# Norms of layer 0's second attention: root, small constant and inversion through logarithm and exponential on ScalarE

### What does this kernel compute?

```python
def _kernel(x):
    return jax.nn.silu(x) + 0.5
...
q = _kernel(q)
ks = _kernel(ks)
q = q / (jnp.linalg.norm(q, axis=-1, keepdims=True) + 1e-06)
ks = ks / (jnp.linalg.norm(ks, axis=-1, keepdims=True) + 1e-06)
...
states = jnp.einsum('kbhnd,kbhne->kbhde', ks, vs)
state = jnp.prod(states, axis=0)
out = jnp.einsum('bhnd,bhde->bhne', q.astype(jnp.float32), state)
...
out = (out - mu) * jax.lax.rsqrt(var + 1e-05) * ln_g + ln_b
out = out @ Wo.T + bo
```

### Which lines change?

ScalarE now does what VectorE did on the norms beside the scaling. Square root is an exponential of half the logarithm, then comes a logarithm with 1e-6 as its bias, and an exponential with scale -1. The two blocks' activations are laid between each other, with `drain` where one reads what another has just written, and the table with both functions is asked for by hand ahead of the first logarithm. The constant is set once by GpSimd.

```diff
@@ block.gpsimd
+            nc.gpsimd.memset(tiny[:], 1e-6).then_inc(tiny_set, 1)
@@ block.scalar
-            def roots(u, m):
+            def log_square(u, m):
                 act.wait_ge(squared, u + 1)
-                nc.scalar.activation(norm[m][:], norm[m][:], ACT.Sqrt).then_inc(rooted, 1)
+                nc.scalar.activation(norm[m][:], norm[m][:], ACT.Ln)
+
+            def root(m):
+                nc.scalar.activation(norm[m][:], norm[m][:], ACT.Exp, scale=0.5)
+
+            def log_norm(m):
+                nc.scalar.activation(norm[m][:], norm[m][:], ACT.Ln, bias=tiny[:])
+
+            def invert(m):
+                nc.scalar.activation(norm[m][:], norm[m][:], ACT.Exp, scale=-1.0).then_inc(rooted, 1)
...
+                if a is not None:
+                    nc.scalar.preload_act_table_set("natural_log_exp_and_others")
+                    log_square(a, 0)
                 if b is not None:
                     keep_out(b, 0)
+                if a is not None:
+                    act.drain()
+                    root(0)
+                if b is not None:
                     keep_out(b + 1, 1)
                 if a is not None:
-                    roots(a, 0)
-                    roots(a + 1, 1)
+                    log_square(a + 1, 1)
+                    act.drain()
+                    log_norm(0)
+                    root(1)
+                    act.drain()
+                    invert(0)
+                    log_norm(1)
+                    act.drain()
+                    invert(1)
                 if following is not None:
                     keep_x(following, 0)
                     keep_x(following + 1, 1)
@@ block.vector
             def scale(u, m):
                 dve.wait_ge(rooted, u + 1)
-                nc.vector.tensor_scalar(norm[m][:], norm[m][:], 1e-6, None, ALU.add)
-                dve.drain()
-                nc.vector.reciprocal(norm[m][:], norm[m][:])
-                dve.drain()
                 heads = a[m][:].rearrange("p t (h d) -> p (t h) d", d=HD)
```

More of the change, by code:

```diff
@@ L1757, in l0_attn_b @@
         norm = s.two("norm", [P, TPB * QK // HD])
-        minus = s.sb("minus", [P, TPB])
+        minus, tiny = s.sb("minus", [P, TPB]), s.sb("tiny", [P, 1])
         qt, state, half_state = s.two("qt", [P, SEQ]), s.two("state", [P, P]), s.two("half_state", [P, P])
@@ L1773, in l0_attn_b @@
         turned_o, ont_ready, y_ready, done = s.sem("turned_o"), s.sem("ont_ready"), s.sem("y_ready"), s.sem("done")
-        bias_added = s.sem("bias_added")
+        bias_added, tiny_set = s.sem("bias_added"), s.sem("tiny_set")
         block = s.block()
@@ L1910, in _ @@
             act.wait_ge(loaded, 16 * len(names))
+            act.wait_ge(tiny_set, 1)
             act.sem_inc(done, 2)
```

### What did one profiled run look like?

The page is one execution under the profiler, slowest core; times in us unless marked ns, Lnnn a source line. Parts: engine busy times, 40 slices in busy tenths (PEclk is TensorE's granted clock), DMA queues, the critical chain, the costliest instruction groups (busy, mean ns, idle before and its releaser), DMA issues. The chain is left out here.

```text
span 4754.2 us, 71326 instructions
## 1 busy us (share of the span) xinstructions
PE 3469.8 (73%) x20906; PEld 2258.9 (48%) x20906; DVE 3138.3 (66%) x6279; ACT 2383.3 (50%) x4522; POOL 2137.2 (45%) x2042
## 2 busy tenths in 40 slices
PE   7766657588883569995547888759974878767786
PEld 5666447533332423333412322336653658645586
DVE  4511770279995278784248999877867766666665
ACT  4444434565551348873335655437653645544355
POOL 0065126479992335552338888601232126400364
PEclk9888769799996779996768988869986879988798
DMA  2012001245550333220234444200000001100112
GB/s 90 22 42 74 8 28 44 86 79 92 90 96 18 84 92 87 86 62 7 74 97 71 74 73 74 49 21 1 1 3 3 0 31 41 67 10 0 35 40 81
DMA packets 224083, 241.75 MB, mean 51 GB/s; under 512 B 39131, under 2 KB 171072, under 8 KB 222000
## 3 DMA queue, kind: packets, MB, share of 16 engines
q1 hardware_dynamic: 201520, 192.59, 17.4%
q0 software_dynamic: 22272, 45.66, 3.2%
HBM read 174.53 MB, written 62.72 MB: 50 GB/s over the span
## 5 line engine op out<-in xcount | busy, mean ns | idle before, releaser
L2594 PE MATMUL s_l_attn_a_y_ps<-XN,c_ident 128*128 128x512 f32 x1024 | 561.5, 656 | 103.3 <-POOL XN L2612 83.0
L2687 DVE TENSOR_TENSOR_SCAN s_l_attn_a_h<-s_l_attn_a_da,XN 128x512 f32<-128x512 f32 x512 | 609.5, 1211 | 39.3 <-ACT s_l_attn_a_da L2602 29.7
L2602 ACT ACTIVATE s_l_attn_a_da<-s_l_attn_a_delta,s_l_attn_a_a 128x510 f32<-128x510 f32 x512 | 343.7, 685 | 309.8 <-DVE s_l_attn_a_h L2687 306.2
L1205 POOL DMA_INDIRECT XNT<-rows_x,s_l_ffn_ffn_from_row x284 | 279.2, 983 | 400.8 <-DVE s_l_ffn_ffn_to_row L1067 315.5
L1079 DVE COPY s_l_ffn_ffn_xt<-s_l_ffn_ffn_turned 128x128 f32<-128x128 f32 x284 | 79.8, 291 | 536.3 <-PE s_l_ffn_ffn_turned L1280 231.2
L1210 POOL DMA_INDIRECT rows_y<-PICK,s_l_ffn_ffn_to_row x284 | 298.5, 1051 | 272.8 <-ACT PICK L1151 213.7
L1291 PE MATMUL s_l_ffn_ffn_up<-s_l_ffn_ffn_xt,s_l_ffn_ffn_own_w 128*128 128x128 f32 x2272 | 328.9, 291 | 108.4 <-DVE s_l_ffn_ffn_xt L1079 101.4
L2594 PEld LDWEIGHTS s_l_attn_a_y_ps<-XN,c_ident 128*128 128x128 f32 x1024 | 180.6, 199 | 427.0 <-POOL XN L2612 309.8
L4550 DVE TENSOR_REDUCE s_l_attn_b_top<-s_l_attn_b_m_ps 128x2 f32<-128x512 f32 x512 | 320.8, 684 | 75.9 <-PE s_l_attn_b_m_ps L4267 74.3
L1301 PE MATMUL s_l_ffn_ffn_down<-down,s_l_ffn_ffn_hid 128*128 x2272 | 320.4, 287 | 67.5 <-DVE s_l_ffn_ffn_hid L1093 50.6
L2612 POOL TENSOR_TENSOR XN<-s_l_attn_a_h,s_l_attn_a_more_c_rows 128x512 f32<-128x512 f32 x256 | 334.1, 1320 | 54.7 <-DVE s_l_attn_a_h L2687 37.5
(11 more groups left out here) (735 smaller groups left out, 8406.5 us busy)
## 6 DMA issues: line engine op xcount, KB each, us to landing
LOG<-s_l_attn_a_c_kept SPq DMA_DIRECT2D x128, 256.0 KB, 4.1
s_l_attn_a_more_c_rows<-s_l_attn_a_c_kept SPq DMA_DIRECT2D x128, 256.0 KB, 4.1
s_l_attn_a_b_rows<-s_l_attn_a_c_kept SPq DMA_DIRECT2D x192, 64.0 KB, 3.5
s_l_attn_b_qr<-s_l_attn_b_q_rows SPq DMA_DIRECT2D x64, 144.0 KB
s_l_attn_b_kr<-s_l_attn_b_k_rows SPq DMA_DIRECT2D x64, 144.0 KB
rows_x<-XN SPq DMA_DIRECT2D x8, 1024.0 KB, 3.9
XN<-rows_y SPq DMA_DIRECT2D x16, 512.0 KB, 4.5
XNT<-rows_y SPq DMA_DIRECT2D x16, 512.0 KB, 7.6
```

The lines of the kernel that those rows point to most:

```text
L1205: nc.gpsimd.indirect_dma_start(xin[j % RING], None, k.rows_x[:, :], bass.IndirectOffsetOnAxis(from_row[:, j:j + 1], 0)).then_inc(gathered[ ...
L2594: last = self.nc.tensor.matmul(self.y_ps[:, i, :], self.k.ident[:], self.hc[n % 2][:, i, :], start=(n == 0 and not begun), stop=(n == NST ...
L2602: self.nc.scalar.activation(self.da_half(g, n, i)[:, :, 1:], self.delta[par][:, i, :].rearrange("p (b t) -> p b t", b=BPG)[:, :, 1:], ACT. ...
L2687: self.nc.vector.tensor_tensor_scan(self.h[n % 2][:, i, :], self.da_half(g, n, i).rearrange("p b t -> p (b t)"), self.u[n % 2][:, i, :], 0 ...
```

### What were the times without the change?

| what | before |
|---|---|
| time, median of 3 runs | 4753.77 us (4751.62 to 4761.18) |
| the profiled execution's own time | 4756.07 us |
| its span | 4754.2 us |
| mean granted clock of TensorE, share of full speed | 0.863 |
| PE busy | 3469.8 us (73%) |
| DVE busy | 3138.3 us (66%) |
| ACT busy | 2383.3 us (50%) |
| POOL busy | 2137.2 us (45%) |
| roots (L1881), first to last start | 512.5 to 633.4 us, 16 of 266 to 283 ns |
| table loads: before the roots (L1881), before silu (L1873) | 8 and 8, 1283 ns each |

### Faster or slower?

Run time went up by 0.82%.

The changed kernel took 4793.5 us (8 runs, 4789.9 to 4798.05) against 4752.7 us (8 runs, 4746.82 to 4761.37): ratio 1.0082, 95% interval 1.0071 to 1.0093, so 41 us or 0.8% slower.

What follows compares the result with a forecast made beforehand. The prediction took each pair to be held by TensorE's projection of the following pair, waiting for ScalarE's copy of x. Seven pairs at 1.85 us, 13 us, led to 4767 us, 0.28% slower, range 4756 to 4783.

Steps and rivals of the forecast that it cites:

- What holds the pair: In each of eight block pairs, TensorE projects the following pair before turning scaled rows, so ScalarE's copy of x sets the pace.
- What ScalarE gains in front of the copy: Six more small activations per pair, 1.4 us, plus four drains, delay ScalarE's copy of x by 1.7 to 2.0 us.
- VectorE's saving is worth nothing: The addition and reciprocal taken off VectorE, 0.75 us per block, only save time in which it then waits for TensorE.
- Seven pairs have a following one: 7 x 1.85 us is 13 us: In the stage, each pair with a following one was to lose 1.85 us, 13 us in all.
- that change of places: On ScalarE, the table load for the roots only swaps places with the two output copies; loads stay two per pair.
- some 1 to 2 us a pair: Case against the range's upper end: TensorE idles longer and its clock stays low longer, 1 to 2 us a pair.
- The last pair's half microsecond: The stage's last pair, with no following pair to project, may win half a microsecond.
- Only there can the time change: Only the stage's eight block pairs, about 17.2 us each and 138 us of the span, can change in time.

### Why was the prediction wrong?

The stage is layer 0's second attention, from the first matmul of its layer norm to the start of the next stage's, taken to within half a microsecond.

**What holds the pair: right.** The prediction said that TensorE's list, with the projection of the following pair ahead of the turning of the scaled rows, ties each pair to ScalarE's copy of x. Moving only that copy in the changed kernel ahead of the last six of the pair's eight logarithms and exponentials brought the stage from 184.7 to 163.1 us, with the same ScalarE work in it.

**What ScalarE gains in front of the copy: right.** The added activations and drains were put at 1.7 to 2.0 us a pair, and the copy came 1.95 us later after the second square. The prediction priced all six additions alike; the logarithm that adds the small constant takes 0.37 us and the others 0.28, which did not matter.

**VectorE's saving is worth nothing: right.** With the addition and reciprocal left out of the kernel before, and nothing added, VectorE was busy for 15.1 us less, waited 15.4 us more for TensorE, and the stage took 159.1 us, between the two values of the kernel before (158.5 and 161.2).

**"Seven pairs have a following one: 7 x 1.85 us is 13 us": the step that failed.** It priced a pair by the delay of the copy alone. The stage grew by 23.5 us (24.7 us in a second pair of traces), pairs from about 17.2 to 20.5 us. The difference is TensorE's clock. The late copy left TensorE idle for 0.80 us in each pair (0.44 before), and the output copies behind the early table load for 2.09 us (0.24 before); the prediction had put that change of places at nothing. The projection then ran for its whole length at a granted clock of 0.50, which is the 1.2 GHz level: its first two matmuls took 2.08 us, its second two 1.91, where 1.12 and 1.02 us are their times at 2.4 GHz. In the kernel before it was mostly the first two alone that were slow. The prediction had this as "some 1 to 2 us a pair" against the upper end of its range, and outside the sum. It belongs in the sum, since it follows from the same change of ScalarE's list. When matmuls without use filled the gaps of the changed kernel, with ScalarE's chain as late as before, the clock stayed at 1.00 over the projection, a pair took 17.94 us in place of 20.5 and the stage 166.0 us in place of 184.7. As an estimate, at the high level the change costs 17.94 less 16.3 us, which is what the kernel before took in the one pair of its trace whose projection ran at the high level, or 1.6 us a pair, a little under the 1.85 us of the sum. The lower clock costs the changed kernel 2.5 us a pair and the kernel before about 0.9 (17.2 less 16.3), so the clock adds another 1.6 us a pair: as much as the delay, and inside the 1 to 2 us that were left out of the sum. With the copy ahead of the last six activations the 0.80 us was gone, 2.08 us of the other wait stayed, and the stage's clock was 0.82, against 0.72 with both and 0.89 with both filled; the longer wait alone was filled in no run. The Trainium skill, "TensorE: Matmul & The Clock Gate", section "A second HAM failure mode: psum-queue depth-cycling", tells of a kernel in which short idle times between groups of matmuls made the clock swing between its two levels; the trace agrees, with 0.50 over the projection behind gaps of 2.09 and 0.80 us, and two like matmuls in 1.12 us, the time at the high level, 9.7 us later.

**The last pair's half microsecond: wrong, and small.** From the last square to the last addition into x it took 16.9 us before and 17.6 us after.

**"Only there can the time change": the second step that failed.** 15.5 us of the profiled difference of 39.0 us lay outside the stage, and they carried the time out of the range: with the stage's 23.5 us alone it would have been about 4777 us, inside 4756 to 4783. 10.7 of them are two later stages whose code did not change, layer 2's second feed-forward (114.6 to 118.5 us) and layer 3's first attention (189.7 to 196.5 us), the second at a clock of 0.80 in place of 0.85 with the same matmuls. All five traces in which VectorE's program was 24 instructions shorter than before had 196.3 to 196.6 us in that attention, the five others 189.4 to 191.3 us, and putting 24 instructions without use back into the changed kernel gave 191.3 us again. The feed-forward followed with one exception: 118.4 to 118.5 us in four of those five traces, 113.7 in the one with TensorE kept busy, and 112.3 to 114.7 in the five others. So the time of the attention goes with the length of VectorE's program ahead of it. By what means is not known. In the medians it is not proved either: the changed kernel with the length put back still stood at 1.0058 (1.0042 to 1.0075) of the kernel before. And how much lies outside the stage differs: by the medians, 41 less 23.5 us leaves some 17 us on the first chip, 31.5 less 24.7 leaves some 7 us on another.

**The main cause.** The change put six more activations and their drains between ScalarE's squares and its copy of x, for which TensorE's list stood still; that delay of 1.95 us a pair, and the lower clock that TensorE had after idling, made the stage 23.5 us longer. With the copy ahead of the last six activations, 21.6 us of them were gone, and the time was 0.20% above the kernel before (0.07 to 0.34%). The rest of the 41 us lies in stages whose code did not change, and its cause stays open.

### What carries over to other kernels?

When work is moved onto an engine, look at what stands behind it in that engine's own list, not only at what the moved result releases: here the norms had time to spare, and the copy behind them had none. When TensorE then waits longer in every round, price its next matmuls at the low level of its clock from rows that show it, and put that into the sum. And an engine whose busy time is highest may still have its gaps where it waits for another; work taken from it comes back as waiting.

### What did the runs show of the hardware?

The logarithm whose bias is a column of a tile took 368 ns at 128x96, the one with none 277 ns: 91 ns more for the pointer. The Trainium skill, "ScalarE: Activation LUTs", section "What ACT_TABLE_LOAD costs", states about 93 ns for each such operand; the trace agrees.

In the six pairs of the changed kernel's loop TensorE idled at most 2.35 us at a time, and in each its clock was at the 1.2 GHz level over the projection of the following pair (matmuls of 2.08 and 1.91 us). Eleven matmuls without use in a pair, in gaps that were there anyway, raised the stage's clock from 0.72 to 0.89.

The same attention stage took 189.4 to 191.3 us or 196.3 to 196.6 us, the longer times in the five programs in which 24 instructions were missing from VectorE's list over 3 ms earlier; one run that put back as many had 191.3 us. Whoever looks for differences of 0.2% in a long program should compare the lengths of the unchanged stages as well.
